# Row statistics made where X is written last, projection bias added in the heads stage, wide loop written out

## What was changed

`stats` becomes one tile that lives as long as X. `out_projection`, `gated_ffn` (but for the last stage) and `routed_ffn` make `bn_stats` of each tile on VectorE after they have written it last, and the next norm leaves its own out (`ready`). That holds for six norms: the first routed stage, the wide stage, the second attention with 16 heads, both gated stages and the attention with heads of 8. The first norm and that of the second routed stage, after the wide stage, make their own as before. The bias of the two attention stages with 16 heads is added to X by GpSimd at the end of its program in `attention`; its load is issued early in that stage. The loop of `wide_attention` is written out for both batches on all four engines.

```diff
-                    for t in range(a, b):
-                        if source is not None and t % TPC == 0:
-                            dve.wait_ge(x_in[t // TPC], 16)
-                        ins = dve.bn_stats(stats[:, t, :], X[:, t, :])
-                    chain(ins)
+                    if not ready:
+                        for t in range(a, b):
+                            if source is not None and t % TPC == 0:
+                                dve.wait_ge(x_in[t // TPC], 16)
+                            ins = dve.bn_stats(stats[:, t, :], X[:, t, :])
+                        chain(ins)
...
 # attention
+                if base is not None:
+                    sp.dma_start(bb[:, :], b_out.partition_broadcast(P)).then_inc(bb_in, 16)
...
                 over_quads(pool, quad)
+                if base is not None:
+                    pool.wait_ge(bb_in, 16)
+                    for t in range(NT):
+                        pool.tensor_tensor(X[:, t, :], X[:, t, :], bb[:, :], ALU.add)
...
 # out_projection
-            @block.gpsimd
-            def _(pool):
-                if bias is not None:
-                    pool.wait_ge(loaded, 16)
-                    for t in range(NT):
-                        pool.tensor_tensor(X[:, t, :], X[:, t, :], bb[:, :], ALU.add).then_inc(added, 1)
...
+                def statistics(n):
+
+                    dve.wait_ge(out, n + 1)
+                    dve.bn_stats(stats[:, n, :], X[:, n, :])
...
                     if n >= 1:
                         summed(n - 1)
+                    if n >= 2:
+                        statistics(n - 2)
                 summed(NT - 1)
+                statistics(NT - 2)
+                statistics(NT - 1)
...
 # gated_ffn
+                def statistics(c):
+
+                    if out is None:
+                        dve.wait_ge(y_out, (c + 1) * E)
+                        for t in range(c * TPC, (c + 1) * TPC):
+                            dve.bn_stats(stats[:, t, :], X[:, t, :])
...
+                    if n >= 2 and (n - 1) % E == 0:
+                        statistics((n - 2) // E)
                 add(N - 2)
                 add(N - 1)
+                statistics(NCH - 1)
...
 # routed_ffn
+                def statistics_after(n):
+
+                    dve.wait_ge(added, n + 1)
+                    dve.bn_stats(stats[:, n // 2, :], X[:, n // 2, :])
...
                     dve.wait_ge(back_in[n % GR], 16 * (n // GR + 1))
+                    if m == 0 and n:
+                        statistics_after(n - 1)
...
                 for n in range(min(2 * HT, STEPS - ADD_AT), 2 * NT):
                     add(n)
+                statistics_after(2 * NT - 1)
...
 # wide_attention, on each of the four engines
-                with dve.Fori(0, B) as b:
+                for b in range(B):
```

More of the change, by code:

```diff
@@ L240, in _, with normed @@
                                        pattern=[[-sign, P]], channel_multiplier=sign).then_inc(built, 1)
-def normed(nc, name, X, ident, xn, second_eps=None, gain=None, shift=None, weights=(), experts=None,
+def normed(nc, name, X, ident, xn, stats, ready, second_eps=None, gain=None, shift=None, weights=(), experts=None,
            source=None):
@@ L254, in normed @@
     with Phase(nc, name) as ph:
-        stats = ph.sb("stats", [P, NT, 6])
         mv = ph.sb("mv", [P, NT, 2])
@@ L366, in _ @@
             def _(act):
-                per = 4 + 5 * double
+                per = 4 + 5 * double - ready
                 def roots(g):
                     a, b = (c * TPC for c in GROUPS[g])
-                    act.wait_ge(step, per * g + 3)
+                    act.wait_ge(step, per * g + 3 - ready)
                     act.activation(root[:, 0, a:b], var_eps[:, 0, a:b], ACT.Sqrt).then_inc(rooted, 1)
                     if double:
-                        act.wait_ge(step, per * g + 7)
+                        act.wait_ge(step, per * g + 7 - ready)
                         act.activation(root[:, 1, a:b], var_eps[:, 1, a:b], ACT.Sqrt).then_inc(rooted, 1)
@@ L736, with attention @@
 PARTS, AT = (1, 0, 1, 1, 1), 1
-def attention(nc, name, first, fetched, q_scr, k_scr, V, O, ident, masks, dh, scale, causal, fills=(), experts=None):
+def attention(nc, name, first, fetched, q_scr, k_scr, V, O, ident, masks, dh, scale, causal, fills=(), experts=None, base=None):
     NQ = q_scr.shape[1]
@@ L854, in attention @@
         filled = ph.sem("filled")
+        if base is not None:
+            X, b_out = base
+            bb, bb_in = ph.sb("bb", [P, D]), ph.sem("bb_in")
         s1_full, s1_free, m_red, m_cut, m_ok = (ph.sem(n) for n in ("s1_full", "s1_free", "m_red", "m_cut", "m_ok"))
@@ L1220, in _, with out_projection @@
                 over_quads(dve, quad)
-def out_projection(nc, name, X, O, ident, weight, bias=None):
+def out_projection(nc, name, X, O, ident, weight, stats):
     quads = O.shape[2] // B
@@ L1227, in out_projection @@
     with Phase(nc, name) as ph:
-        bb = ph.sb("bb", [P, D])
         ohi, olo = ph.sb("ohi", [P, 2, KT, P], F32R), ph.sb("olo", [P, 2, KT, P], F32R)
@@ L1231, in out_projection @@
         py = ph.psum("py", [P, 2, CH])
-        loaded, added = ph.sem("loaded"), ph.sem("added")
         turn, hi_ok, lo_ok, mul, out = (ph.sem(n) for n in ("turn", "hi_ok", "lo_ok", "mul", "out"))
         with nc.Block() as block:
-            @block.sync
-            def _(sp):
-                if bias is not None:
-                    sp.dma_start(bb[:, :], bias.partition_broadcast(P)).then_inc(loaded, 16)
-            @block.gpsimd
-            def _(pool):
-                if bias is not None:
-                    pool.wait_ge(loaded, 16)
-                    for t in range(NT):
-                        pool.tensor_tensor(X[:, t, :], X[:, t, :], bb[:, :], ALU.add).then_inc(added, 1)
             @block.tensor
@@ L1281, in summed @@
                     dve.wait_ge(mul, n + 1)
-                    if bias is not None:
-                        dve.wait_ge(added, n + 1)
                     dve.tensor_tensor(X[:, n, :], py[:, n % 2, 0:D], X[:, n, :], ALU.add).then_inc(out, 1)
+                def statistics(n):
+                    dve.wait_ge(out, n + 1)
+                    dve.bn_stats(stats[:, n, :], X[:, n, :])
                 for n in range(NT):
@@ L1293, in _, with gated_ffn @@
                         summed(n - 1)
+                    if n >= 2:
+                        statistics(n - 2)
                 summed(NT - 1)
-def gated_ffn(nc, name, X, xn, experts, out=None):
+                statistics(NT - 2)
+                statistics(NT - 1)
+def gated_ffn(nc, name, X, xn, experts, stats, out=None):
     xhi, xlo = xn
@@ L1420, in expert_rows, with routed_ffn @@
         yield first[:, :, 2 * IN:W1], gate_w.rearrange("(k p) e -> p k e", p=P)
-def routed_ffn(nc, name, X, ident, cuts, xs, ys, transform=None):
+def routed_ffn(nc, name, X, ident, cuts, xs, ys, stats, ready, transform=None):
     order = [SHARED, *range(NE)]
@@ L1462, in routed_ffn @@
         whi, wlo = ph.sb("whi", [P, (NE + 1) * WE], F32R), ph.sb("wlo", [P, (NE + 1) * WE], F32R)
-        stats, mv = ph.sb("stats", [P, NT, 6]), ph.sb("mv", [P, NT, 2])
+        mv = ph.sb("mv", [P, NT, 2])
         var_eps, root, rstd, shifts = (ph.sb(n, [P, NT]) for n in ("var_eps", "root", "rstd", "shifts"))
@@ L1698, in roots @@
                     a, b = GROUPS[g]
-                    act.wait_ge(step, 4 * g + 3)
+                    act.wait_ge(step, (4 - ready) * g + 3 - ready)
                     act.activation(root[:, a:b], var_eps[:, a:b], ACT.Sqrt).then_inc(rooted, 1)
@@ L1785, in statistics @@
                 def statistics(a, b):
+                    ins = None
                     for t in range(a, b):
-                        ins = dve.bn_stats(stats[:, t, :], X[:, t, :])
-                    return ins
+                        if not ready:
+                            ins = dve.bn_stats(stats[:, t, :], X[:, t, :])
+                    return ins
+                def statistics_after(n):
+                    dve.wait_ge(added, n + 1)
+                    dve.bn_stats(stats[:, n // 2, :], X[:, n // 2, :])
                 def variances(g, ins):
                     a, b = GROUPS[g]
-                    chain(ins)
+                    if not ready:
+                        chain(ins)
                     for t in range(a, b):
@@ L2034, in _ @@
             def _(pool):
-                with pool.Fori(0, B) as b:
+                for b in range(B):
                     for t in range(ST):
@@ L2045, in _ @@
                 pe.sem_inc(work_full, STEPS)
-                with pe.Fori(0, B) as b:
+                for b in range(B):
                     def step(at, out, pairs):
@@ L2112, in _ @@
                 act.wait_ge(loaded, 16 * len(loads))
-                with act.Fori(0, B) as b:
+                for b in range(B):
                     for n, (w, m, c) in enumerate(QK):
@@ L2232, in build @@
         X = sb("X", [P, NT, D])
```

(22 more changed lines are left out.)

## What the kernel has to compute

```python
x = x + L0_attn_a(layernorm(x))   # 16 heads of 16, root-mean-square norms, biases, "+ bo"
x = x + L0_ffn(layernorm(x))      # 8 experts, top 2, and a shared one
x = x + L0_attn_b(layernorm(x))   # one head of 256 (the "wide" stage), biases
x = x + L0_ffn(layernorm(x))
x = x + L1_attn_a(layernorm(x))   # 16 heads of 16, causal, own layer norm with gain, "+ bo"
x = x + L1_ffn(layernorm(x))      # gated, hidden 1024, Walsh-Hadamard transform of the hidden row
x = x + L1_attn_b(layernorm(x))   # 32 heads of 8 over 8 key heads, causal
x = x + L1_ffn(layernorm(x))
```

## Where the time went without the edit

| what | us |
|---|---|
| median of 3 runs (2475.15 to 2476.02) | 2475.76 |
| the profiled execution's own time | 2478.96 |
| its span in the profile | 2477.1 |
| TensorE busy | 2157.7 (87%) |
| VectorE busy | 1687.7 (68%) |
| ScalarE busy | 1320.7 (53%) |
| GpSimd busy | 374.2 (15%) |

### One profiled run, no edit

One profiled execution on the slowest core, in us unless ns is written; L12 is line 12 of the kernel. 1 busy time (PEld: TensorE's weight loads), 2 busy tenths in 40 slices (PEclk: granted clock), 3 DMA queues, 4 the chain that ended last, 5 costly groups with the idle time before them and its releaser, 6 DMA issues. The chain is left out here.

```text
span 2477.1 us, 40288 instructions
## 1 busy us (share of the span) xinstructions
PE 2157.7 (87%) x13236; PEld 1252.3 (51%) x13236; DVE 1687.7 (68%) x4572; ACT 1320.7 (53%) x2760; POOL 374.2 (15%) x416
## 2 busy tenths in 40 slices
PE   5599999987965897892799997997899999999799
PEld 3323333237954776892533334786333333333688
DVE  4799999726656355654688874566788888884665
ACT  4527777765643334463446775324176767667322
POOL 4130010024133000523210003201100000000300
PEclk9769999998987998996879998998699999999799
DMA  1554353117440004452554320101211001010100
GB/s 53 128 139 89 76 96 58 54 52 271 140 141 22 1 0 178 140 152 65 130 63 50 48 28 22 33 1 41 60 19 18 17 16 16 19 19 1 52 18 18
DMA packets 114686, 157.47 MB, mean 64 GB/s; under 512 B 25768, under 2 KB 87720, under 8 KB 113096
## 3 DMA queue, kind: packets, MB, share of 16 engines
q1 hardware_dynamic: 108344, 138.18, 23.1%
q0 software_dynamic: 6144, 16.79, 2.1%
HBM read 101.86 MB, written 57.49 MB: 64 GB/s over the span
## 5 line engine op out<-in xcount | busy, mean ns | idle before, releaser
L1129 ACT ACTIVATE a_at_PR<-a_at_s 128x512 f32<-128x512 f32 (+3 forms) x896 | 438.5, 555 | 210.9 <-PE a_at_s L1041 161.2
L1154 DVE TENSOR_REDUCE a_at_mxp<-a_at_s 128x1 f32<-128x512 f32 x640 | 405.1, 682 | 42.7 <-PE a_at_s L1026 41.0
L1129 ACT ACTIVATE b_at_PR<-b_at_s 128x512 f32<-128x512 f32 (+3 forms) x768 | 342.5, 490 | 144.7 <-PE b_at_s L1045 99.3
L1151 DVE CUSTOM_DVE_ANT_0 b_at_junk<-b_at_s,b_at_mask 128x128 bf16<-128x128 f32 (+3 forms) x512 | 237.7, 485 | 49.7 <-PE b_at_s L1026 35.9
L1060 PE MATMUL a_at_o<-a_at_PR,a_at_VS 128*32 128x512 f32 (+3 forms) x1792 | 218.2, 559 | 0.1
L1026 PE MATMUL a_at_s<-a_at_K,a_at_Q 99*128 99x512 bf16 (+1 forms) x560 | 203.9, 374 | 6.3 <-DVE a_at_mxp L1151 3.4
L1154 DVE TENSOR_REDUCE b_at_mxp<-b_at_s 128x1 f32<-128x512 f32 x256 | 175.8, 687 | 30.7 <-PE b_at_s L1026 27.6
L1041 PE MATMUL a_at_s<-a_at_Q,a_at_K 99*128 99x512 bf16 (+3 forms) x560 | 188.9, 357 | 5.3 <-ACT a_at_PR L1129 5.1
L1060 PE MATMUL b_at_o<-b_at_PR,b_at_VS 128*32 128x512 f32 (+3 forms) x1536 | 163.7, 498 | 0.1
L1026 PE MATMUL b_at_s<-b_at_K,b_at_Q 99*128 99x512 bf16 (+1 forms) x480 | 152.6, 338 | 9.9 <-DVE b_at_mxp L1151 6.2
L1026 PE MATMUL a_at_s<-a_K,a_Q 99*128 99x512 bf16 (+1 forms) x336 | 137.0, 427 | 18.9 <-PEq L64 12.2
(11 more groups left out here) (356 smaller groups left out, 4973.7 us busy)
## 6 DMA issues: line engine op xcount, KB each, us to landing
m_xb<-xs SPq DMA_DIRECT2D x92, 128.0 KB, 2.2
ys<-m_ysb SPq DMA_DIRECT2D x92, 128.0 KB, 1.7
cuts<-a_at_w_cut SPq DMA_DIRECT2D x9, 1232.0 KB, 5.4
m_whi<-cuts SPq DMA_DIRECT2D x18, 616.0 KB, 9.7
m_wlo<-cuts SPq DMA_DIRECT2D x18, 616.0 KB, 10.8
a_at_Q<-q SPq DMA_DIRECT2D x60, 128.0 KB
a_at_K<-k SPq DMA_DIRECT2D x60, 128.0 KB
q<-a_p_q SPq DMA_DIRECT2D x48, 128.0 KB, 2.2
```

Source lines behind the costliest of these rows:

```text
L1129: act.activation(PR[:, n % 4, h, q0:CH], s2[:, bank2(q, n, h), q0:CH], ACT.Exp, scale=scale).then_inc(p_ready, 1)
L1151: dve.tensor_tensor_reduce(junk[:, bank, 0:cols], s1[:, bank, 0:cols], mask[:, CH - cols:CH], 1.0, NEG, ALU.add, ALU.max, to).then_inc(s1_ ...
L1154: dve.tensor_reduce(to, s1[:, bank, 0:cols], AX.X, ALU.max).then_inc(s1_free, 1)
```

## Timing with the edit

The edit hardly moved the run time (-0.31%).

The changed kernel took 2467.09 us (median of 9 runs, 2466.07 to 2469.61) against 2475.76 us (9 runs beside it, 2472.05 to 2478.56). The ratio is 0.9969, with an interval of 0.9961 to 0.9977: faster by 0.31%, some 8 us, where 20 us were forecast. The time lies just above the range of 2446 to 2465 us.

A forecast was written before the change was run, and what follows sets the result against it. At a norm TensorE waits for VectorE's scaling, so statistics there bound the path. About 22 us from them less 7 leaves 15; bias 3.5 and loop 2 make about 20 us gained: 2455 us, range 2446 to 2465.

The forecast's parts named there:

- The step that failed: In five norms and the first routed stage: statistics worth at most 29 us leave the path; about 22 us remain after GpSimd's holds.
- The danger that it named: GpSimd's weight cutting holds the scaling: 2.5 us off each for wide stage and second 16-head attention, about 1.5 us others together.
- The first routed stage: At its norm: the eight statistics made ahead of its tiles leave the path, a gain of 2.7 us as upper bound.
- The stages that now make the statistics: Cost there: about 0.6 us twice and 1.6 us once in routed and gated stages, 1.5 us per out-projection; about 7 us.
- The bias: In two out-projections: the first sum's 2.32 us wait, mostly beyond the product, goes as GpSimd adds the bias; about 3.5 us.
- The loop: In the wide loop: TensorE is busy 63.55 of 72.00 us; writing out removes only waits against registers, about 2 us.

## Afterwards

### Why the prediction was right and wrong

**The main cause.** The way was forecast right and the size too large: 8.7 us came where 20 were forecast, because the norms gave back far less than the statistics that left them. Five norms lost 26.7 us of statistics and became only 8.0 us shorter (137.7 to 129.7 us). What stood behind the statistics moved up into two waits: VectorE's waits for the roots that ScalarE takes rose by 12.6 us, and the time for which GpSimd's cutting of the weights held VectorE's operations rose by 6.5 us. VectorE's waits for the roots (us in total, times, longest), in the kernel before:

```profile
DVE a_n_rstd L331 <- ACT a_n_root L372: 2.7, 4, 1.7
DVE f_n_rstd L331 <- ACT f_n_root L372: 1.4, 4, 0.4
DVE b_n_rstd L331 <- ACT b_n_root L372: 1.4, 4, 0.4
DVE a_n_rstd L338 <- ACT a_n_root L375: 1.4, 4, 0.3
```

and in the changed kernel:

```profile
DVE b_n_rstd L331 <- ACT b_n_root L372: 6.2, 4, 1.9
DVE a_n_rstd L331 <- ACT a_n_root L372: 6.0, 4, 3.5
DVE f_n_rstd L331 <- ACT f_n_root L372: 5.9, 4, 1.9
DVE a_n_rstd L338 <- ACT a_n_root L375: 1.4, 4, 0.3
```

`a_n` are the norms ahead of the two 16-head attentions, `b_n` those ahead of the wide stage and of the attention with heads of 8, `f_n` those ahead of the gated stages. The rows add up to 6.9 us before and 19.5 after, 1.4 us of each in the first norm of the program, which kept its statistics. By norm, in us from the timelines; "held" is what the six scalings took beyond 2.02 us, their time with GpSimd idle, and the operations on 4 or 12 columns beyond 0.18 us:

| norm ahead of | waits for roots, before | changed | held by GpSimd, before | changed |
|---|---|---|---|---|
| the wide stage | 0.7 | 3.3 | 2.6 | 4.8 |
| the second 16-head attention | 2.7 | 6.0 | 1.3 | 2.5 |
| the first gated stage | 0.7 | 2.9 | 2.8 | 3.0 |
| the attention with heads of 8 | 0.7 | 2.9 | 0.7 | 2.8 |
| the second gated stage | 0.7 | 2.9 | 1.7 | 2.5 |
| sum | 5.5 | 18.1 | 9.1 | 15.6 |

26.7 less 12.6 and 6.5 is 7.6 us, close to the 8.0 us that the norms lost. When ScalarE's root of the later tiles was put ahead of the high part, and GpSimd began to cut the weights only after the scaling, the waits for roots were 8.6 us, no scaling and no small operation was held, the norms took 111.6 us and the kernel 2452.35 us, against 2467.09 us with the change alone. Either edit alone gave 4.0 and 10.6 us of the norms (2463.83 and 2459.40 us).

**The step that failed: ScalarE was put at nothing.** Of 29 us of statistics the prediction took off 6.5 us for GpSimd, "which leaves about 22 us", and nothing for any other engine: it followed VectorE's chain and never asked when ScalarE would be free for the root. That is the 12.6 us. ScalarE's program has the high part of the first chunk ahead of the root of the later tiles, and this part waits for TensorE's transposes. Before, the root waited for VectorE (VectorE's wait of 0.35 us is the root itself, 0.21 us, and its handover). Ahead of the wide stage the variances were ready 4.0 us after the norm's first VectorE instruction instead of 10.0, and VectorE waited 1.94 us for the root; in the second 16-head norm it waited 3.46 us. These later roots make 9.5 of the 12.6 us. The other 3.1 us are the first root of each norm, where ScalarE's table load of 1.28 us stands: ahead of the wide stage VectorE's first wait became 1.34 us instead of 0.34. No edit here took the table load away.

**The danger that it named: GpSimd, 6.5 us forecast, 6.5 seen.** The prediction saw the right row, a 12-column addition of 1.72 us that ended with GpSimd's subtraction, and named the scaling as what would be held next. The total came out as forecast, but the shares did not (2.1, 1.2 and 3.2 us for the wide stage, the second 16-head norm and the others, against 2.5, 2.5 and 1.5), so the fit is in part luck: no row stood behind the sizes. Ahead of the wide stage the scalings went from 2.02 to 6.45 us while two held small operations were freed; with 2.6 us more for the roots that norm gave 0.6 us, where about 2.9 were forecast. A price for the scalings stood in the old trace, in the norm ahead of the first gated stage, where GpSimd was at work beside them (here in the kernel before):

```profile
1546.17 3.97 DVE L346 TENSOR_SCALAR f_n_xt<-X,f_n_mv,f_n_rstd 128x256 f32<-128x256 f32 x6
```

The Trainium skill, "SBUF — State Buffer", section "Who interferes with whom", has GpSimd and a VectorE instruction in a two-port mode, which `tensor_scalar` can enter, take turns at one shared pair of ports, each holding it for a whole instruction. The traces agree: the scalings took 2.02 us with GpSimd idle, and 6.45 and 7.80 us when 3.4 to 3.6 us long subtractions of GpSimd stood beside them.

**The first routed stage: 2.7 us forecast, 0.9 seen.** Its transposes began 2.64 us after its first VectorE instruction instead of 3.50. Here too ScalarE takes the second root behind the scaling of four tiles, and VectorE waited 1.82 us for it.

**The stages that now make the statistics: 7 us forecast, about 3.3 seen.** The routed stages took nothing: from the last write to the next norm it is 4.06 us, 4.08 before, as the barrier behind them covers it. The gated stage took 1.42 us (2.23 instead of 0.81 us from the last write to the next norm), against 1.6 forecast. In the out-projection two tiles took 2.16 us instead of 2.13, and the end 0.66 us more; from the first transpose to the next norm the three stages took 1.0, 0.8 and 0.1 us more than in a run of the changed kernel with the statistics put back into the norms (2481.16 us), 1.9 us together, where 4.5 were forecast.

**The bias: 3.5 us forecast, about 0.9 seen.** In that same run the two out-projections were 0.5 and 0.4 us shorter than in the kernel before; the third, which has no bias, was 0.2 us shorter too, so the figure is rough. The wait of 2.32 us for GpSimd was real and is gone, but most of it did not reach the later sums: in the changed kernel TensorE's granted clock was 0.50 in that stretch (the lower of its two levels, 1.2 GHz) after TensorE had stood idle at the change of stages, and the second sum came 1.71 us after the first, 0.69 before. The wait was read as the price, but the products behind it were hardly earlier, so each stage gained only 0.4 to 0.5 us.

**The loop: 2 us forecast.** With the loop written out and nothing else the kernel took 2473.2 us, a ratio of 0.9991 (0.9981 to 1.0001). The size agrees, but the interval reaches no change at all.

**The sum by the parts.** Norms 8.0, first routed stage 0.9, loop 2.2, bias 0.9, less about 3.3 for the statistics made elsewhere: 8.7 us, as the medians have it. With the statistics moved and nothing else the kernel took 2472.17 us, 2 to 4 us less than before, where these parts have 5.6 us for them; in that run's trace the attention with heads of 8 took 5.1 us longer, which no part here accounts for. That the sum fits so well is in part chance: the two profiled executions, from which most parts are read, lie 12.0 us apart, and norms with the same instructions differ by 1 to 2 us between traces.

### What to carry to other kernels

Before work is taken off one engine's chain, follow the new chain through the programs of the other engines in their order: what was in time behind the old work may be the next wait, and its price is not in the old waits. Here that was 12.6 us of waits for ScalarE. Where an engine moves forward in time, look which instructions it will then meet, price the hold by the operations that will stand there, and look for a stage of the same trace in which they are held already. Moving freed work and mending the order that it hid belong in one change: here the kernel gained about 8 us without the mending and about 22 with it, though some of that the mending might have given the kernel before as well, which no run tried.

### What was not expected of the hardware

GpSimd's work at the same time made six scalings of 128x256 take 6.45 and 7.80 us instead of 2.02, and starting GpSimd 3.1 us later (8.4 instead of 5.2 us after the norm's first VectorE instruction, ahead of the wide stage) lost nothing in that norm: its cutting ended at 762.75, with the norm's last subtraction at 762.78. A subtraction with both inputs in SBUF was held in the same way in the second 16-head norm when the cutting was late (here with the root ahead of the high part too):

```profile
1158.19 2.54 DVE L317 TENSOR_TENSOR a_xlo<-a_n_full,a_xhi 128x1024 fp32r<-128x1024 f32 x1 [3.38 <-ACT a_xhi L399]
```

It takes 1.22 us there with GpSimd idle, and 1.22 us in the other norms even beside GpSimd, where one input is in PSUM.

The attention with heads of 8 showed two rhythms with the same instructions: 31.88 us for a group of four heads, or 32.23. The longer one came in two kernels, that with the statistics put back into the norms (2481.16 us) and that with the statistics moved and nothing else (2472.17 us), and stayed through most of the stage, 4.7 to 5.1 us in all, in the profiled executions. In one of them VectorE's idle rows of 0.38 us show where the time is, in the other there is one such row only, of 0.3 us, as in the changed kernel, whose rhythm is the shorter one. What sets the rhythm stays open; no run here isolates it, and it is more than half as large as the effect of the whole change.
